# Turning the softmax weights ahead of the output projection, in a software pipeline of local attention layers

## The chip, the core and the metric

The program runs on one core of one Trainium2 chip. The metric is device microseconds of that core for one execution; the time of a kernel is the median of its runs. PE is TensorE (matmuls; PEld its weight loads), DVE is VectorE, ACT is ScalarE, POOL is GpSimd, SP is SyncE, which issues the transfers. Everything is in float32.

## The reference, cut to what matters

A gated stack of attention and feed-forward layers over x of shape (4, 256, 128). The change touches only the second part, six local layers, each of them attention and then a feed-forward block:

```python
def attn_layer(x, Wqkv, qs, ksc, Wo):       # 16 heads of 64
    q, k, v = jnp.split(x @ Wqkv, 3, -1)
    q, k = l2norm(q) * qs, l2norm(k) * ksc
    q = q * cos * scale + rotate_half(q) * sin * scale
    k = k * cos * inv + rotate_half(k) * sin * inv
    # windows of 32 queries, each against its own and the previous window's keys
    sim = jnp.where(mask, lowest, jnp.einsum('bhwie,bhwje->bhwij', bq, bk2) * QK_SCALE)
    out = jnp.einsum('bhwij,bhwje->bhwie', jax.nn.softmax(sim, -1), bv2)
    return out.reshape(b, n, INNER) @ Wo
for i in range(DEPTH):                      # 6
    x = attn_layer(shift_tokens(x), Wqkv[i], q_scale[i], k_scale[i], Wo[i]) + x
    x = ffn_layer(shift_tokens(x), ln_g[i], ln_b[i], W1[i], b1[i], W2[i], b2[i]) + x
```

Before these six layers stands a cross attention of 16 heads; behind them stand three more pairs of cross attention and feed-forward (the tail). Neither is touched.

## The kernel before, in words

The local layers are cut into 96 units: 6 layers, 4 batches, 2 halves of 128 tokens, 2 halves of the heads. Every engine runs the same loop over slots (`LOCAL_SLOTS`), and in slot s it works on several units at once, each at its own stage: unit s is multiplied out into queries, values and keys; unit s-2 (`TURN`) has its queries and keys turned (transposed through PE); unit s-3 (`SCORE`) is scored, masked and has its maxima taken; unit s-4 (`SOFT`) is exponentiated and summed; unit s-5 (`VALUE`) has its weights normalised, turned and multiplied with the values; unit s-6 (`OUT`) is projected and added to the residual stream. One batch is four units, so the feed-forward work of a batch falls once into every four slots: two gate products in slots that divide by four, a hidden product on PE in the next, the last hidden part on DVE in the one after. The order of the work is written out by hand; each engine takes its instructions in that order, and the engines wait for each other through semaphores (`e.wait_ge`).

The order in slot s, as far as the change and the prediction touch it:

- PE (`pe_local`): query product of s (L616), turned queries of s-2 (L645, four transposes), output projection of s-6 (L717, eight matmuls), the two gate products where there are any (L557, L558), value product (L636) and key product (L625) of s, turned weights of s-5 (L686, four transposes), scores of s-3 (L675, 64 entries), weighted values of s-5 (L702, 64 entries), the rest of the feed-forward, turned keys of s-2 (L653).
- ACT (`act_local`): squares of the queries of s (L765), exponentials of s-4 (L810), copies of the turned queries (L772 is the squares of the keys, L779 the copy of the values, L786 that of the queries), then the copy of the turned weights of s-5 (L817), of the turned keys (L795), of the weighted values (L825), then three small steps for the norms.
- DVE (`dve_local`): residual of s-6 (L947, L948, waits for the output projection), in one slot of four the last hidden part (L971), products of the queries of s with the rotary tables (L906 to L908), totals of s-4 (L936, L938), products of the keys of s (L906 to L908 again, wait for L772), mask of s-3 (L928) and its maxima (L930), two sums for the norms (L915, L916).
- POOL (`pool_local`): normalise s-5 (L1053), finish the keys of s-1 (L1027), normalise its queries (L1034), finish the queries of s (L1022), subtract the maxima of s-3 (L1047, waits for L930), normalise the keys of s-1 (L1041), and at the end of a layer eight small products for the next layer's rotary tables (L538).

The step that moves, with its waits:

```python
def pe_turn_weights(e, s, m, u):
    e.wait_ge(s["normalised"], u + 1)   # POOL, L1053, first of its slot
    if u:
        e.wait_ge(s["o_kept"], u)       # ACT, L825, of the slot before
```

Of the kernel before, what the change touches and what calls it, by code (L numbers as in the profile page):

```python
# [196 lines left out]
TURN, SCORE, SOFT, VALUE, OUT = 2, 3, 4, 5, 6  # L197
# [15 lines left out]
def ended(slot, lag):  # L213
    lb, rest = divmod(slot - lag, LAYER_UNITS)
    return lb if rest == 0 and 0 <= lb < DEPTH * B else None
# [17 lines left out]
def pe_ln_centre(e, s, m, bank, src):  # L233
    e.matmul(bank[:, 0:N], m.centre, src, start=True, stop=True, skip_group_check=True).then_inc(s["ln_centred"], 1)  # L234
# [27 lines left out]
def pe_ln4(e, s, m, first, bufs):  # L262
    for b in range(B):
        pe_ln_var(e, s, m, first + b, ln_views(bufs[b]), m.bank[2 * b])
# [277 lines left out]
def pe_centre(e, s, m, lb):  # L542
    e.wait_ge(s["y_added"], 4 * lb + 4)
    if lb:
        e.wait_ge(s["a01_done"], lb)
    pe_ln_centre(e, s, m, m.bank[FB], m.zs[lb % B])


def pe_var(e, s, m, lb):
    pe_ln_var(e, s, m, 2 * B + lb, ln_views(m.ln_local), m.bank[FB])  # L550


def pe_gates(e, s, m, lb):
    stage, b = home_of(lb)
    w1 = m.W(stage, "W1")
    e.wait_ge(s["xn_scaled"], lb + 1)
    e.matmul(m.bank[FB][:, 0:N], w1[:, FF:FF + P], m.xn[b], start=True, stop=True, skip_group_check=True)  # L557
    e.matmul(m.bank[FB][:, N:2 * N], w1[:, FF + P:FF + 2 * P], m.xn[b], start=True, stop=True,  # L558
             skip_group_check=True).then_inc(s["gate01_made"], 1)
# [42 lines left out]
def live(u):  # L602
    return 0 <= u < UNITS


def pe_query(e, s, m, u):
    lb, stage, b, t, half = unit_of(u)
    if t == 0 and half == 0:
        e.wait_ge(s["z_ready"], max(lb + 1, B))
        if b == 0 and stage % 2:  # L610
            e.wait_ge(s["slot1_loaded"], loaded(stage))
        if b == 0 and stage % 2 == 0:
            e.wait_ge(s["slot0_loaded"], loaded(stage))
    if u:
        e.wait_ge(s["q_products"], u)
    e.matmul(m.bank[QB], m.zs[b][:, t * P:(t + 1) * P], m.W(stage, "Wqkv")[:, half * BANK:(half + 1) * BANK], start=True,  # L616
             stop=True, skip_group_check=True).then_inc(s["q_made"], 1)


def pe_key(e, s, m, u):  # L620
    lb, stage, b, t, half = unit_of(u)
    at = INNER + half * BANK
    if u:
        e.wait_ge(s["k_products"], u)
    e.matmul(m.bank[KB], m.zs[b][:, t * P:(t + 1) * P], m.W(stage, "Wqkv")[:, at:at + BANK], start=True,  # L625
             stop=True, skip_group_check=True).then_inc(s["k_made"], 1)


def pe_value(e, s, m, u):
    lb, stage, b, t, half = unit_of(u)  # L630
    at = 2 * INNER + half * BANK
    if 0 < u <= VALUE:
        e.wait_ge(s["v_kept"], u)
    if u > VALUE:
        e.wait_ge(s["o_kept"], u - VALUE)
    e.matmul(m.bank[VB], m.zs[b][:, t * P:(t + 1) * P], m.W(stage, "Wqkv")[:, at:at + BANK], start=True,  # L636
             stop=True, skip_group_check=True).then_inc(s["v_made"], 1)


def pe_turn_query(e, s, m, u):  # L640
    e.wait_ge(s["q_rotated"], u + 1)
    if u:
        e.wait_ge(s["k_kept"], u)
    for r in range(UP):
        made = e.transpose(m.bank[TB][:, r * P:(r + 1) * P], m.rot_q[u % ROTS][:, r * P:(r + 1) * P], m.ident)  # L645
    made.then_inc(s["q_turned"], 1)
# [10 lines left out]
def pe_scores(e, s, m, u):  # L657
    lb, stage, b, t, half = unit_of(u)
    qT, kT = split(m.qT[u % 2], UP), split(m.kT[(lb % 2) * 2 + half], UP)
    e.wait_ge(s["k_kept"], u + 1)  # L660
    if u >= OUT - SCORE:
        e.wait_ge(s["y_added"], u - (OUT - SCORE) + 1)
    if u:
        e.wait_ge(s["masked"], u)
    opened, renewed = done_by(u + SCORE, HIDE), done_by(u + SCORE, RENEW)
    if opened:
        e.wait_ge(s["a2_done"], opened)
    if renewed:
        e.wait_ge(s["z_ready"], B + renewed)
    for r in range(UP):  # L670
        for i in range(4):
            for z in range(2):
                rows = slice(z * DH, (z + 1) * DH)
                at = t * P + i * WINDOW
                made = e.matmul(m.bank[S0 + z][i * WINDOW:(i + 1) * WINDOW, r * SPAN:(r + 1) * SPAN],  # L675
                                qT[rows, r, i * WINDOW:(i + 1) * WINDOW], kT[rows, r, at:at + SPAN], start=True,
                                stop=True, skip_group_check=True)
    made.then_inc(s["scored"], 1)


def pe_turn_weights(e, s, m, u):
    e.wait_ge(s["normalised"], u + 1)
    if u:
        e.wait_ge(s["o_kept"], u)
    for k in range(UP):
        made = e.transpose(m.bank[PB][:, k * P:(k + 1) * P], m.e[u % ES][:, k * P:(k + 1) * P], m.ident)  # L686
    made.then_inc(s["p_turned"], 1)


def pe_weighted(e, s, m, u):  # L690
    v, pT = m.v64[u % 6].rearrange("p (i k d) -> p i k d", i=4, k=UP), m.pT[u % 2]
    e.wait_ge(s["p_kept"], u + 1)
    e.wait_ge(s["v64_odd"] if u % 2 else s["v64_even"], windows_loaded(u))
    e.wait_ge(s["v_kept"], min(u + VALUE + 1, UNITS))
    for c in range(2):
        for i in range(4):
            for y in range(2):
                k = 2 * c + y
                at, to = k * P + i * WINDOW, c * P + i * WINDOW
                for x in range(2):  # L700
                    rows = slice(x * DH, (x + 1) * DH)
                    made = e.matmul(m.bank[PB if x else VB][y * DH:(y + 1) * DH, to:to + WINDOW], v[rows, i, k, :],  # L702
                                    pT[rows, at:at + WINDOW], start=True, stop=True, skip_group_check=True)
    made.then_inc(s["o_made"], 1)


def pe_out(e, s, m, u):
    lb, stage, b, t, half = unit_of(u)
    wo, oT = m.W(stage, "Wo"), m.oT[u % 2]
    e.wait_ge(s["o_kept"], u + 1)  # L710
    if u + OUT - SCORE > UNITS:
        e.wait_ge(s["y_added"], u)
    else:
        e.wait_ge(s["masked"], u + OUT - SCORE)
    for k in range(UP):
        c = half * UP + k
        made = e.matmul(m.bank[S0][:, N:N + P], wo[:, c * D:(c + 1) * D], oT[:, k * P:(k + 1) * P], start=(k == 0),  # L717
                        stop=(k == UP - 1), skip_group_check=True)
    made.then_inc(s["y_made"], 1)


def pe_local(e, s, m):
    e.wait_ge(s["x_done"], B)
    for b in range(B):
        pe_ln_centre(e, s, m, m.bank[2 * b], m.x[b])
    pe_ln4(e, s, m, B, m.ln_first)
    for slot in range(LOCAL_SLOTS):
        if live(slot):
            pe_query(e, s, m, slot)
        if live(slot - TURN):  # L730
            pe_turn_query(e, s, m, slot - TURN)
        if live(slot - OUT):
            pe_out(e, s, m, slot - OUT)
        if ended(slot, GATES) is not None:
            pe_gates(e, s, m, ended(slot, GATES))
        if live(slot):
            pe_value(e, s, m, slot)
            pe_key(e, s, m, slot)
        if ended(slot, CENTRE) is not None:
            pe_centre(e, s, m, ended(slot, CENTRE))  # L740
        if live(slot - VALUE):
            pe_turn_weights(e, s, m, slot - VALUE)
        if live(slot - SCORE):
            pe_scores(e, s, m, slot - SCORE)
        if live(slot - VALUE):
            pe_weighted(e, s, m, slot - VALUE)
        if ended(slot, VAR) is not None:
            pe_var(e, s, m, ended(slot, VAR))
        if ended(slot, OPEN) is not None:
            pe_hidden(e, s, m, ended(slot, OPEN))  # L750
        if ended(slot, LAST) is not None:
            pe_last_hidden(e, s, m, ended(slot, LAST), min(slot - SCORE + 1, UNITS))
        if ended(slot, GATE2) is not None:
            pe_last_gate(e, s, m, ended(slot, GATE2))
        if live(slot - TURN):
            pe_turn_key(e, s, m, slot - TURN)
        if ended(slot, MERGE) is not None:
            pe_ffn_out(e, s, m, ended(slot, MERGE), min(slot - SCORE + 1, UNITS))
# [1191 lines left out]
def build(nc, x_in, ctx_in, gates_in, const_in, packs_in, out):  # L1950
    with ExitStack() as stack:
# [4 lines left out]
        @block.tensor  # L1956
        def _(e):
            pe_cross0(e, s, m)
            pe_local(e, s, m)
            pe_tail(e, s, m)  # L1960
# [154 lines left out]
```

## Time and profile before

| | |
|---|---|
| median of three runs | 1402.86 us (1399.28 to 1403.01) |
| the profiled execution: its time, its span | 1402.63 us, 1400.8 us |
| PE busy, share of the span | 1272.3 us, 91% |
| DVE busy | 980.5 us, 70% |
| ACT busy | 934.2 us, 67% |
| POOL busy | 741.9 us, 53% |
| mean granted clock of PE | 0.963 of full speed |
| first query product of the local layers | 187.8 us from the span's start |
| last output projection of the local layers | 1030.8 us from the span's start |

Busy times are unions of an engine's instructions; the ends of PE's matmuls are modelled, so its share is an upper reading. A granted clock of 1.00 is the higher of PE's two levels (2.4 GHz), 0.50 the lower (1.2 GHz). In rows of the timeline the bracket at the end is the idle time of the engine just before the instruction, and what ended it.

### The profile page before, as it was taken

What the parts mean: (1) busy time and instruction counts of PE and PEld (TensorE: products, weight loads), DVE (VectorE), ACT (ScalarE), POOL (GpSimd) and SP (SyncE); (2) the same over time, 40 slices, a digit from 0 to 9 for tenths busy, and PEclk for the clock granted to TensorE, in tenths of its full rate; (3) what the DMA queues carried; (4) which work ended last, traced back from release to release, by engine and by line L of the source; (5) the groups of instructions that cost most, each with busy time, mean ns of one, the idle gap of its engine ahead of it and who ended that gap; (6) DMA issues with size and microseconds to landing.
All of it is one profiled execution on the core that took longest, in us unless ns stands there. A gap on an engine that the chain in (4) does not pass through costs nothing. (4 is left out here: it accounts for less than half of the span.)

```text
span 1400.8 us, 44886 instructions
## 1 busy us (share of the span) xinstructions
PE 1272.3 (91%) x17964; PEld 908.1 (65%) x17964; DVE 980.5 (70%) x2443; ACT 934.2 (67%) x2301; POOL 741.9 (53%) x749
## 2 busy tenths in 40 slices
PE   6999978999999999999999999999878898998767
PEld 4777635667776677677667676767657566775443
DVE  3666658888887888788778888888635524554657
ACT  5777745677776777777677777777546545644971
POOL 3444438887887787878687878777510001002100
PEclk9999989999999999999999999999889978999998
DMA  4000033222234223322332233223102000000000
GB/s 195 1 1 1 1 117 71 68 65 57 66 77 118 63 60 102 96 65 62 94 94 63 62 100 99 63 59 85 43 2 98 1 0 26 1 0 1 1 1 16
DMA packets 68319, 76.95 MB, mean 55 GB/s; under 512 B 14864, under 2 KB 62992, under 8 KB 67600
## 3 DMA queue, kind: packets, MB, share of 16 engines
q1 hardware_dynamic: 68112, 74.07, 19.9%
q8 instruction: 144, 2.36, 0.7%
q14 instruction: 63, 0.52, 0.1%
HBM read 26.31 MB, written 0.52 MB: 19 GB/s over the span
## 5 line engine op out<-in xcount | busy, mean ns | idle before, releaser
L1047 POOL TENSOR_TENSOR arena<-arena,small 128x512 f32<-128x512 f32 x96 | 100.1, 1043 | 155.6 <-DVE small L930 155.6
L795 ACT ACTIVATE arena<-banks 128x512 f32<-128x512 f32 x96 | 57.4, 598 | 147.2 <-PE banks L653 146.9
L906 DVE TENSOR_TENSOR arena<-banks,rotary 128x512 f32<-128x512 f32 x192 | 131.7, 686 | 31.6 <-ACT arena L765 18.2
L1022 POOL TENSOR_TENSOR arena<-arena 128x512 f32<-128x512 f32 x96 | 122.6, 1277 | 38.4 <-DVE arena L908 38.4
L702 PE MATMUL banks<-arena 64*64 64x32 f32 x6144 | 114.3, 222 | 18.7 <-issue 10.5
L1027 POOL TENSOR_TENSOR arena<-arena 128x512 f32<-128x512 f32 x96 | 122.6, 1277 | 2.1 <-DVE arena L908 2.1
L702 PEld LDWEIGHTS banks<-arena 64*64 64x64 f32 x6144 | 101.8, 136 | 29.3 <-ACT arena L817 12.5
L503 POOL TENSOR_TENSOR arena<-arena,small 128x512 f32<-128x512 f32 x64 | 66.5, 1040 | 87.0 <-DVE small L437 87.0
L616 PE MATMUL banks<-slot,z 128*128 128x512 f32 x192 | 102.5, 616 | 6.9 <-DVE z L996 3.4
L717 PE MATMUL banks<-arena,slot 128*128 128x128 f32 x768 | 106.0, 282 | 2.1 <-ACT arena L825 1.9
L1034 POOL TENSOR_TENSOR arena<-arena,small 128x512 f32<-128x512 f32 x96 | 100.4, 1046 | 1.4 <-ACT small L805 1.4
L1053 POOL TENSOR_TENSOR arena<-arena,small 128x512 f32<-128x512 f32 x96 | 100.0, 1042 | 0.9 <-DVE small L938 0.9
L636 PE MATMUL banks<-slot,z 128*128 128x512 f32 x192 | 100.5, 606 | 0.0
L1041 POOL TENSOR_TENSOR arena<-arena,small 128x512 f32<-128x512 f32 x96 | 100.0, 1042 | 0.0
L625 PE MATMUL banks<-slot,z 128*128 128x512 f32 x192 | 99.5, 600 | 0.3 <-DVE arena L908 0.3
L717 PEld LDWEIGHTS banks<-arena,slot 128*128 128x128 f32 x768 | 95.2, 195 | 3.7 <-ACT arena L825 3.1
L645 PEld LDWEIGHTS banks<-constants,arena 128*128 128x128 f32 x384 | 44.0, 145 | 73.2 <-issue 73.1
L947 DVE TENSOR_TENSOR z<-z,banks 64x128 f32<-64x128 f32 x96 | 26.6, 277 | 92.1 <-PE banks L717 92.1
L383 ACT ACTIVATE arena<-arena,small 128x256 f32<-128x256 f32 x128 | 63.7, 500 | 39.8 <-DVE small L466 39.8
L675 PE MATMUL banks<-arena 64*32 64x64 f32 x6144 | 83.6, 225 | 1.0 <-DVE arena L971 0.5
L675 PEld LDWEIGHTS banks<-arena 64*32 64x32 f32 x6144 | 68.2, 106 | 18.6 <-issue 18.5
L908 DVE TENSOR_TENSOR arena<-banks,rotary 128x256 f32<-128x256 f32 x192 | 79.6, 414 | 0.0
(311 smaller groups left out, 3341.0 us busy)
## 6 DMA issues: line engine op xcount, KB each, us to landing
arena<-arena SPq DMA_DIRECT2D x576, 64.0 KB
slot<-in_pack_dram SPq DMA_DIRECT2D x28, 339.5 KB
arena<-arena SPq DMA_DIRECT2D x288, 32.0 KB
slot<-in_pack_dram SPq DMA_DIRECT2D x2, 2713.5 KB
slot<-in_pack_dram SPq DMA_DIRECT2D x1, 3333.0 KB
slot<-in_pack_dram SPq DMA_DIRECT2D x1, 2316.5 KB
slot<-in_pack_dram SPq DMA_DIRECT2D x4, 337.0 KB
slot<-in_pack_dram SPq DMA_DIRECT2D x7, 158.0 KB
```

The lines of the kernel that those rows point to most:

```text
L616: e.matmul(m.bank[QB], m.zs[b][:, t * P:(t + 1) * P], m.W(stage, "Wqkv")[:, half * BANK:(half + 1) * BANK], start=True, stop=True, skip_gr ...
L636: e.matmul(m.bank[VB], m.zs[b][:, t * P:(t + 1) * P], m.W(stage, "Wqkv")[:, at:at + BANK], start=True, stop=True, skip_group_check=True).t ...
L675: made = e.matmul(m.bank[S0 + z][i * WINDOW:(i + 1) * WINDOW, r * SPAN:(r + 1) * SPAN], qT[rows, r, i * WINDOW:(i + 1) * WINDOW], kT[rows, ...
L702: made = e.matmul(m.bank[PB if x else VB][y * DH:(y + 1) * DH, to:to + WINDOW], v[rows, i, k, :], pT[rows, at:at + WINDOW], start=True, st ...
L717: made = e.matmul(m.bank[S0][:, N:N + P], wo[:, c * D:(c + 1) * D], oT[:, k * P:(k + 1) * P], start=(k == 0), stop=(k == UP - 1), skip_gro ...
L906: e.tensor_tensor(rot, made, cos, ALU.mult)
L1022: e.tensor_tensor(m.rot_q[u % ROTS], m.rot_q[u % ROTS], m.sin_q[u % 2], ALU.add).then_inc(s["q_added"], 1)
L1027: e.tensor_tensor(m.rot_k[u % ROTS], m.rot_k[u % ROTS], m.sin_k[u % 2], ALU.add).then_inc(s["k_added"], 1)
L1034: e.tensor_tensor(q, q, stretch(m.local_small[u % 4][:, 0:UH], DH), ALU.mult).then_inc(s["q_rotated"], 1)
L1041: e.tensor_tensor(k, k, stretch(m.local_small[u % 4][:, UH:2 * UH], DH), ALU.mult).then_inc(s["k_rotated"], 1)
L1047: e.tensor_tensor(p, p, stretch(m.local_small[u % 4][:, 16:24], SPAN), ALU.subtract).then_inc(s["lowered"], 1)
L1053: e.tensor_tensor(p, p, stretch(m.local_small[u % 4][:, 32:40], SPAN), ALU.mult).then_inc(s["normalised"], 1)
```

## The change

In PE's slot, the turned weights of unit s-5 are issued directly behind the turned queries of unit s-2, so ahead of the output projection of s-6, the gate products, the value and key products of s and the centring matmul. They keep their waits. Nothing else moves, on PE or on another engine; the step issues four transposes and no transfer.

```diff
         if live(slot - TURN):
             pe_turn_query(e, s, m, slot - TURN)
+        if live(slot - VALUE):
+            pe_turn_weights(e, s, m, slot - VALUE)
         if live(slot - OUT):
             pe_out(e, s, m, slot - OUT)
         if ended(slot, GATES) is not None:
@@
         if ended(slot, CENTRE) is not None:
             pe_centre(e, s, m, ended(slot, CENTRE))
-        if live(slot - VALUE):
-            pe_turn_weights(e, s, m, slot - VALUE)
         if live(slot - SCORE):
             pe_scores(e, s, m, slot - SCORE)
```

## Rows read from the trace of the kernel before

**Rows 1.** Busy time in the local layers; last columns: granted clock, transfers.

```profile
231.00:995.00 764.00, 734.51 (x14323) 531.91 (x14322) 635.60 (x1386) 563.82 (x1199) 607.35 (x601) 1.00 0.31 77
```

**Rows 2.** Waits, whole span: us in total, times, longest.

```profile
PE banks L686 <- POOL arena L1053: 7.1, 6, 1.8
```

**Rows 3.** Timeline of PE, slots 39 and 40: start, length.

```profile
505.15 0.60 PE L645 MATMUL banks<-constants,arena 128*128 128x128 f32 x4
...
512.04 0.63 PE L645 MATMUL banks<-constants,arena 128*128 128x128 f32 x4
512.51 1.09 PE L717 MATMUL banks<-arena,slot 128*128 128x128 f32 x8
513.43 0.60 PE L557 MATMUL banks<-xn,slot 128*128 128x256 f32 x2
...
514.30 1.02 PE L636 MATMUL banks<-slot,z 128*128 128x512 f32 x2
...
516.02 0.60 PE L686 MATMUL banks<-constants,arena 128*128 128x128 f32 x4
```

**Rows 4.** Timeline of DVE and POOL, slot 39 into slot 40.

```profile
506.75 0.27 DVE L947 TENSOR_TENSOR z<-z,banks 64x128 f32<-64x128 f32 x1
...
509.45 0.68 DVE L906 TENSOR_TENSOR arena<-banks,rotary 128x512 f32<-128x512 f32 x1
...
512.20 1.04 POOL L1047 TENSOR_TENSOR arena<-arena,small 128x512 f32<-128x512 f32 x1 [1.60 <-DVE small L930]
...
513.20 1.04 POOL L1041 TENSOR_TENSOR arena<-arena,small 128x512 f32<-128x512 f32 x1
...
513.63 0.28 DVE L947 TENSOR_TENSOR z<-z,banks 64x128 f32<-64x128 f32 x1 [0.33 <-PE banks L717]
...
514.20 1.04 POOL L1053 TENSOR_TENSOR arena<-arena,small 128x512 f32<-128x512 f32 x1
...
516.85 0.69 DVE L906 TENSOR_TENSOR arena<-banks,rotary 128x512 f32<-128x512 f32 x1
```

**Rows 5.** First and last of 91 residual steps of DVE, 90 slots apart.

```profile
229.83 0.28 DVE L947 TENSOR_TENSOR z<-z,banks 64x128 f32<-64x128 f32 x1 [0.64 <-PE banks L717]
...
995.63 0.27 DVE L947 TENSOR_TENSOR z<-z,banks 64x128 f32<-64x128 f32 x1
```

**Rows 6.** Timeline of DVE, a slot with the last hidden part.

```profile
531.44 0.48 DVE L971 SCALAR_TENSOR_TENSOR arena<-banks,slot,arena 85x256 f32<-85x256 f32 x1
531.84 0.68 DVE L906 TENSOR_TENSOR arena<-banks,rotary 128x512 f32<-128x512 f32 x1
```

**Rows 7.** Timeline of POOL, the end of a layer.

```profile
581.93 2.07 POOL L538 TENSOR_TENSOR rotary<-constants,slot 128x64 f32<-128x64 f32 x8
583.96 1.04 POOL L1053 TENSOR_TENSOR arena<-arena,small 128x512 f32<-128x512 f32 x1
```

**Rows 8.** Timeline of PE: three stalls, and two steps at the lower clock.

```profile
223.80 0.66 PE L686 MATMUL banks<-constants,arena 128*128 128x128 f32 x4 [1.50 <-POOL arena L1053]
...
442.21 0.63 PE L653 MATMUL banks<-constants,arena 128*128 128x128 f32 x4 [1.81 <-issue]
...
997.71 0.66 PE L686 MATMUL banks<-constants,arena 128*128 128x128 f32 x4 [1.75 <-POOL arena L1053]
...
1003.72 1.09 PE L645 MATMUL banks<-constants,arena 128*128 128x128 f32 x4 [0.78 <-ACT arena L795]
...
1004.60 1.91 PE L717 MATMUL banks<-arena,slot 128*128 128x128 f32 x8
```

**Rows 9.** Granted clock (third number from the end) behind those stalls.

```profile
223.80:227.40 3.60, 3.11 (x137) 2.74 (x138) 3.53 (x10) 1.88 (x4) 3.41 (x3) 1.00 0.26 58
...
442.30:445.90 3.60, 3.60 (x14) 2.42 (x15) 0.72 (x2) 2.96 (x8) 3.60 (x10) 0.56 0.34 81
...
997.70:1006.50 8.80, 8.02 (x151) 6.97 (x152) 1.76 (x4) 3.79 (x8) 5.22 (x5) 0.58 0.01 2
...
1003.72:1006.52 2.80, 2.80 (x13) 2.80 (x14) 0.00 (x0) 1.72 (x4) 0.00 (x0) 0.50 0.00 0
```

## The prediction

> **What bounds the kernel now.** I read four views, in this order. First the busy times in the local layers [rows 1]: PE is busy in 734.5 of 764.0 us there, 96%, at the full granted clock, and no other engine is above 84% (DVE 635.6). So PE's own work sets the pace of a slot. Then the waits: the step that is to move stands behind POOL for 7.1 us in the whole span [rows 2]; where it is issued now, its input is nearly always there. Third, the timeline of two slots on PE [rows 3] and of the same two on DVE and POOL [rows 4]. It answers the question on which all hangs: when is the input of the turned weights ready, against the place to which they move? In slot 40 the turned queries start at 512.04 and the next step at 512.51, which is when the moved step would be next. POOL's normalisation, which it waits for, starts at 514.20 and ends at 515.24. So the moved step would stand for 2.7 us, and PE takes its work in order: output projection, gates, values and keys stand behind it. Last, the pace of the slots: the residual step of DVE starts at 229.83 in slot 6 and at 995.63 in slot 96 [rows 5], 765.8 us for 90 slots, 8.51 us each. With 96% busy that is 8.18 us of PE work per slot.
>
> **The chain that the change closes.** The stall isn't just added once, because what it waits for hangs on what it holds up. In order: PE's output projection releases DVE's residual step (at 513.63, after an idle of 0.33 us that the projection ended) [rows 4]. DVE takes its slot in order from there: residual, query products, totals, key products, mask, maxima. The maxima release POOL's subtraction (512.20, after 1.60 us of idle that DVE ended), then POOL normalises the keys (513.20) and, first in its next slot, the weights (514.20 to 515.24). Before the change the projection did not wait for these weights, so this loop was open. Now it is closed: normalisation, turned weights, projection, residual, DVE's slot, three POOL steps, next normalisation. The slot can't be shorter than the sum around it.
>
> **The sum at full clock.** From the residual step of slot 39 (506.75) to the end of the normalisation in slot 40 (515.24) pass 8.49 us, with DVE and POOL working back to back in the parts that count [rows 4]. From the start of four transposes to the residual step behind the eight matmuls of the projection pass 513.63 - 512.04 = 1.59 us [rows 3, 4]; the turned weights are four transposes of the same size (0.60 against 0.63 us), so I take that length for them too. The handover from POOL to PE I estimate at 0.05, as near as the projection's end and the residual are (0.03). A plain slot is then 8.49 + 1.59 + 0.05 = 10.13 us.
>
> Two extras in every four slots lie on this loop. The last hidden part on DVE takes 531.84 - 531.44 = 0.40 us [rows 6] between residual and query products. In a gate slot values and keys come later by 514.30 - 513.43 = 0.87 us [rows 3]; the key products of DVE then start 516.85 - 513.63 = 3.22 us behind the residual, against 509.45 - 506.75 = 2.70 in slot 39 [rows 4], so 0.52. The rest of the feed-forward lies outside the loop, on engines that will now have idle time. Four slots: 4 x 10.13 + 0.40 + 0.52 = 41.44 us; 90 slots are 22.5 such groups, 932.4 us. At the end of five layers POOL builds the next tables between the keys and the normalisation, 583.96 - 581.93 = 2.03 us [rows 7], 10.2 us together. That makes 942.6 against 765.8: **+176.8 us**. The first six slots and the last few, where no queries or keys are made, I leave as they are.
>
> What the change saves is nothing: the transposes cost the same at either place, no instruction or transfer goes away, and ACT's copy of the turned weights still stands behind its squares of the keys in ACT's order, so the weighted values don't come earlier. SP's transfers of the values start when the values are copied, five slots before they are used; a longer slot gives them more time, not less.
>
> **The clock.** PE's work of 8.18 us in a mean slot of 10.36 leaves 8.7 us of idle in four slots. A slot without feed-forward work takes 512.04 - 505.15 = 6.89 us on PE [rows 3], so 3.24 of it fall there; a gate slot (10.65 us, with 0.87 and some 0.4 more of gate work) has 2.5, the other two 1.5 each. About 0.5 of each lies ahead of the weighted values, whose copy comes behind the keys' squares; so the moved step stands 2.7, 2.0, 1.0 and 1.0 us. Behind stalls of 1.75 and 1.81 us the granted clock fell to means of 0.58 and 0.56, behind one of 1.50 it stayed at 1.00 [rows 8, 9]. The first two stalls are on the falling side, the others not. At the lower level transposes and projection took from 1003.72 to 1006.51, 2.79 us [rows 8], at a granted 0.50 [rows 9], against 1.56 at full clock (512.04 to 513.60): 1.23 more, on the loop. In the gate slot slower gates, values and keys lie on it too; I take 1.5 (estimate). As 1.50 and 1.75 are close, I let 4 in 5 of the long stalls and 3 in 5 of the next have their fall: 0.8 x 1.5 (the gate slot stands behind the longest) + 0.6 x 1.23 = 1.9 in four slots, **44 us** in 22.5 groups. Bounds: none falls, 0; all four do, 90 x 1.23 + 22.5 x 0.27 = 117 us.
>
> Here the Trainium skill has a rule of its own (TensorE: Matmul & The Clock Gate, section "Why this matters for your kernels"): it warns of idle gaps between bursts of matmuls, but only of gaps longer than any that I find at the moved step. By that rule the clock term would be 0 and the time 1579 us, the second case below. The trace does not agree: 1.75 us of idle was enough [rows 8, 9].
>
> Sum: the profiled execution took 1402.63 us, 0.2 below the median of the three runs; 1402.63 + 176.8 + 44 = 1623 us.
>
> **Rivals.**
> (a) Forecast, the closed loop with some of the stalls followed by the lower clock: 1623 us (1590 to 1665). Chance 0.66.
> (b) The loop closes, but the clock stays up, since stalls fall where they don't count: 1579 us. Only the closeness of 1.50 to 1.75 speaks for it. Chance 0.16.
> (c) Every stall is followed by the lower clock, or the slower PE makes the scores late for DVE's mask too: 1402.6 + 176.8 + 117 = 1696 us. For it: a slower PE lengthens the slot, which keeps the stalls long. Against it: it also fills them. Chance 0.11.
> (d) The stall is paid but only partly comes round: PE stays the bound with half of slot 40's 2.7 us added to each slot, 90 x 1.35 = 122, so 1524 us. It needs DVE to work ahead of the residual; its order doesn't allow it. Chance 0.04.
> (e) Not slower: POOL and DVE have slack, run ahead, and have the weights ready when PE comes. That decides from a chain of at most 8.51 - 1.64 = 6.87 us between residual and normalisation; then the time is 1403 us. Rows 4 show 8.49, made of DVE and POOL instructions that the change does not shorten. Chance 0.03.
> That the step doesn't get issued at its new place is excluded by PE's fixed order.
>
> **How the numbers follow.** The time is that of (a), 1623. A range from 1572 to 1690 holds (a) and (b) and part of (c); below it lie (d) and (e), above it the rest of (c). Slower by over 0.3% (4 us, about what a measurement of this kernel can tell from no change) are (a) to (d): 0.97. Of (e) I give 0.02 to no change and 0.01 to faster.
>
> **What would show it.** PE's wait L686 on L1053 grows from 7.1 us to some 120 to 180 us and comes at most slots. The residual steps lie 10.1 to 11.5 us apart, a plain slot at full clock 10.1. From residual to normalisation stay 8.5 us. DVE's wait at L947 for L717 grows to over 200 us, as DVE's work per slot stays. PE's share falls to about 80%, and the granted clock in the local layers from 1.00 to about 0.95. The tail keeps its length. The prediction is wrong if L686 finds its input ready, if the loop from residual to normalisation is shorter than 8 us, or if the clock stays at 1.00 (then 1579).

## The result, and the profile after

The changed kernel takes 1611.8 us (median of 6 runs, 1604.7 to 1618.7) against 1398.7 us for the kernel before (6 runs): ratio 1.151, 95% interval 1.147 to 1.156. It is slower by 213 us; the prediction said 220, with 1572 to 1690 us as its range. The profiled execution took 1609.8 us with a span of 1608.0.

First the page of the kernel after: busy times, and the groups whose idle time grew most (count, then busy us and mean ns, then idle us just before them and its releaser).

```profile
PE 1314.6 (82%) x17964; PEld 912.4 (57%) x17964; DVE 981.7 (61%) x2443; ACT 945.3 (59%) x2301; POOL 743.4 (46%) x749
...
L1047 POOL TENSOR_TENSOR arena<-arena,small 128x512 f32<-128x512 f32 x96 | 100.1, 1043 | 240.4 <-DVE small L930 240.4
L947 DVE TENSOR_TENSOR z<-z,banks 64x128 f32<-64x128 f32 x96 | 26.8, 279 | 291.8 <-PE banks L717 291.8
L779 ACT ACTIVATE arena<-banks 128x512 f32<-128x512 f32 x96 | 57.3, 597 | 185.0 <-PE banks L636 185.0
L1022 POOL TENSOR_TENSOR arena<-arena 128x512 f32<-128x512 f32 x96 | 122.1, 1272 | 154.5 <-DVE arena L908 154.5
L686 PE MATMUL banks<-constants,arena 128*128 128x128 f32 x384 | 66.3, 298 | 154.1 <-POOL arena L1053 152.8
```

Every engine but PE is busy for the same time as before to within about 11 us, and the instruction counts are the same; most of the 207 us that the span grew by are idle time. PE is busy for 42 us more with the same instructions, and only a part of that is the lower clock (below): in the slots at a full granted clock, too, PE's busy time is 0.2 to 0.5 us longer than before (a plain slot has a median of 7.08 us against 6.81), about 26 us in all. That part is most likely how busy time is counted: the record of a step overlaps the next one (four transposes take 0.63 us, and the next step starts 0.47 behind their start [rows 3]), and counts in full where PE stands behind it. And the idle time is spread round a ring: PE waits for POOL (L686 on L1053), DVE for PE (L947 on L717), POOL for DVE (L1047 on L930); ACT, beside it, waits for PE's late value products (L779 on L636). No engine is the bound any more. PE's wait at the moved step was 7.1 us at 6 places [rows 2] and is now 152.8 us at 90:

```profile
PE banks L686 <- POOL arena L1053: 152.8, 90, 4.7
```

The slots show the ring closed. PE's timeline of the kernel after, from slot 37 to slot 39, beside that of DVE and POOL:

```profile
562.52 0.66 PE L686 MATMUL banks<-constants,arena 128*128 128x128 f32 x4 [1.76 <-POOL arena L1053]
563.01 1.06 PE L717 MATMUL banks<-arena,slot 128*128 128x128 f32 x8
...
572.66 0.66 PE L686 MATMUL banks<-constants,arena 128*128 128x128 f32 x4 [0.82 <-POOL arena L1053]
...
583.18 0.66 PE L686 MATMUL banks<-constants,arena 128*128 128x128 f32 x4 [0.98 <-POOL arena L1053]
```

```profile
564.11 0.28 DVE L947 TENSOR_TENSOR z<-z,banks 64x128 f32<-64x128 f32 x1 [3.58 <-PE banks L717]
...
568.80 0.69 DVE L930 TENSOR_REDUCE small<-arena 128x8 f32<-128x512 f32 x1
...
574.25 0.28 DVE L947 TENSOR_TENSOR z<-z,banks 64x128 f32<-64x128 f32 x1 [2.79 <-PE banks L717]
```

```profile
569.57 1.04 POOL L1047 TENSOR_TENSOR arena<-arena,small 128x512 f32<-128x512 f32 x1 [2.14 <-DVE small L930]
570.57 1.04 POOL L1041 TENSOR_TENSOR arena<-arena,small 128x512 f32<-128x512 f32 x1
571.57 1.04 POOL L1053 TENSOR_TENSOR arena<-arena,small 128x512 f32<-128x512 f32 x1
```

Follow one turn: the turned weights start at 562.52, the projection at 563.01, the residual step at 564.11 (1.59 behind the turned weights). DVE's maxima end at 569.49, POOL subtracts, normalises the keys and then the weights, which end at 572.61: 8.50 us behind the residual step. The next turned weights start 0.05 later, at 572.66: a turn of 10.14 us, where 10.13 was worked out from [rows 3, 4]. The turn to 583.18 has the last hidden part on DVE and takes 10.52 (10.53 worked out).

The whole stretch answers to [rows 5]: residual steps of slots 6 and 96, and the local layers by windows.

```profile
232.41 0.28 DVE L947 TENSOR_TENSOR z<-z,banks 64x128 f32<-64x128 f32 x1 [3.58 <-PE banks L717]
...
1193.99 0.28 DVE L947 TENSOR_TENSOR z<-z,banks 64x128 f32<-64x128 f32 x1 [4.09 <-PE banks L717]
```

```profile
232.00:1194.00 962.00, 774.39 (x14329) 536.10 (x14328) 638.42 (x1390) 575.70 (x1203) 612.36 (x603) 0.98 0.25 61
```

90 slots take 961.6 us against 765.8, 195.8 more. PE is busy for 80% of it, not 96% [rows 1]. Outside the 90 slots the span is 646.4 us against 635.0: 2.6 more ahead of slot 6 (the first residual step starts at 232.41, not 229.83) and 8.8 behind slot 96. 195.8 + 11.4 = 207.2 is what the two profiled executions differ by.

### The profile page after: what moved, and what is told of

It reads as the page before. It is cut to its first block and busy times, and to the rows that moved or that the text cites. A ratio compares the mean times of both kernels' runs of the same rounds, so it can differ in the third digit from the quotient of the medians.

```text
span 1608.0 us, 44886 instructions
## 1 busy us (share of the span) xinstructions
PE 1314.6 (82%) x17964; PEld 912.4 (57%) x17964; DVE 981.7 (61%) x2443; ACT 945.3 (59%) x2301; POOL 743.4 (46%) x749
## 5 line engine op out<-in xcount | busy, mean ns | idle before, releaser
L1047 POOL TENSOR_TENSOR arena<-arena,small 128x512 f32<-128x512 f32 x96 | 100.1, 1043 | 240.4 <-DVE small L930 240.4
L947 DVE TENSOR_TENSOR z<-z,banks 64x128 f32<-64x128 f32 x96 | 26.8, 279 | 291.8 <-PE banks L717 291.8
L686 PE MATMUL banks<-constants,arena 128*128 128x128 f32 x384 | 66.3, 298 | 154.1 <-POOL arena L1053 152.8
L779 ACT ACTIVATE arena<-banks 128x512 f32<-128x512 f32 x96 | 57.3, 597 | 185.0 <-PE banks L636 185.0
L906 DVE TENSOR_TENSOR arena<-banks,rotary 128x512 f32<-128x512 f32 x192 | 131.6, 685 | 33.6 <-ACT arena L772 21.9
L702 PE MATMUL banks<-arena 64*64 64x32 f32 x6144 | 113.8, 221 | 39.0 <-ACT arena L817 26.7
L795 ACT ACTIVATE arena<-banks 128x512 f32<-128x512 f32 x96 | 57.4, 598 | 149.0 <-PE banks L653 148.8
L686 PEld LDWEIGHTS banks<-constants,arena 128*128 128x128 f32 x384 | 42.5, 147 | 176.4 <-POOL arena L1053 174.7
L702 PEld LDWEIGHTS banks<-arena 64*64 64x64 f32 x6144 | 101.4, 135 | 55.5 <-ACT arena L817 37.8
L717 PE MATMUL banks<-arena,slot 128*128 128x128 f32 x768 | 109.8, 290 | 0.1
L636 PE MATMUL banks<-slot,z 128*128 128x512 f32 x192 | 103.5, 622 | 0.0
L675 PEld LDWEIGHTS banks<-arena 64*32 64x32 f32 x6144 | 67.2, 105 | 63.9 <-issue 63.9
L717 PEld LDWEIGHTS banks<-arena,slot 128*128 128x128 f32 x768 | 101.0, 205 | 0.6 <-ACT arena L825 0.6
L1053 POOL TENSOR_TENSOR arena<-arena,small 128x512 f32<-128x512 f32 x96 | 100.0, 1041 | 0.9 <-DVE small L938 0.9
```

What stands on the lines that cost most here:

```text
L906: e.tensor_tensor(rot, made, cos, ALU.mult)
L1047: e.tensor_tensor(p, p, stretch(m.local_small[u % 4][:, 16:24], SPAN), ALU.subtract).then_inc(s["lowered"], 1)
L1053: e.tensor_tensor(p, p, stretch(m.local_small[u % 4][:, 32:40], SPAN), ALU.mult).then_inc(s["normalised"], 1)
```

## The experiments

Each ran against the kernel before on the same chip. "After" is the changed kernel; the names begin with a for edits of the changed kernel, with b for edits of the one before, with ao for a third place of the step. Where only one run is named, the time is that of one profiled execution.

**The ring made shorter by a known step (a_keys_first).** POOL's two steps change places:

```diff
+            pool_norm_key(e, s, m, slot - 1)   # behind pool_norm_query
         if live(slot):
             pool_add_query(e, s, m, slot)
         if live(slot - SCORE):
             pool_lower(e, s, m, slot - SCORE)
-        if live(slot - 1):
-            pool_norm_key(e, s, m, slot - 1)
```

> The changed kernel, with POOL normalising the keys (L1041) ahead of subtracting the maxima instead of behind it; same work, one POOL step less between maxima and normalised weights. Closed loop: the loop is shorter by one such step, 1.00 us from start to start, so a plain slot takes 9.1 in place of 10.1 us and 90 slots lose 90 us, and a few falls of the clock fewer: 1500 to 1525 us. Rival, the late projection and late value and key products cost by themselves (PE's order, not POOL's normalisation, sets the slot): unchanged, 1605 to 1620 us.

One run: 1524.2 us, against 1609.8. The 90 slots take 873.0 us, 88.6 less, for 90 steps of 1.00 us taken out of the ring. PE's wait at the step falls from 152.8 to

```profile
PE banks L686 <- POOL arena L1053: 66.7, 52, 3.6
```

PE's order is that of the changed kernel, and the work of all engines is the same. So POOL's steps between the maxima and the normalised weights are on the ring, with their full length, and the rival falls.

**The ring cut (a_early), and the same edit without the change (b_early).** POOL normalises a unit's weights one slot earlier, in its idle time ahead of the subtraction:

```diff
-        if live(slot - VALUE):
-            pool_normalise(e, s, m, slot - VALUE)   # first in the slot
+        if live(slot - SOFT):
+            pool_normalise(e, s, m, slot - SOFT)    # ahead of pool_lower
```

> The changed kernel, with POOL normalising the weights one slot earlier, in the idle time ahead of subtracting the maxima; the turned weights stay ahead of the projection. Closed loop: the loop is cut, the turned weights find their input ready, the slot goes back to PE's work: 1390 to 1410 us, and PE's wait of L686 on L1053 is under 10 us. Rival, the late projection and late products cost by themselves: still above 1500 us.

> Control: the kernel before with the same earlier normalisation. Closed loop: POOL's place mattered for 7 us of waits only, 1390 to 1403 us, no change to 0.6% faster. Rival, the earlier normalisation is a gain of its own that would hide a cost of the new place: under 1385 us, and clearly below the changed kernel with the same edit.

a_early: 1440.6 us, ratio to before 1.028 (1.026 to 1.031). The wait at L686 is gone from the 90 slots (one of 2.72 us is left behind them), and 171 of the 213 us with it. But 1390 to 1410 was expected: some 40 us of the new place are not the ring's. b_early: 1394.7 us, ratio 0.996 (0.994 to 0.999), a gain of 0.4%, as the control allowed; it is the fastest version of all. So a_early is 46 us above its own control. Of PE's waits over the whole span, the longest of those that lie in the local layers, first of a_early and then of b_early:

```profile
PE banks L702 <- ACT arena L817: 32.1, 69, 2.0
...
PE banks L702 <- issue: 16.7, 15, 2.2
```

```profile
PE banks L702 <- ACT arena L817: 17.4, 25, 3.7
```

In the kernel before, turned weights and scores lie between the key product and the weighted values (L702), and ACT's squares of the keys and its copy mostly fit in. With the step ahead, ACT still copies behind those squares, and only the scores lie between the key product and L702: PE stands at 69 slots in place of 25. The line with "issue" is of stops for which the profile names no releaser; b_early has 4.3 us of them at 7 places (last section).

**The rest of a_early (a_early_copy, ao_early, ao_early_copy).** Two edits, alone and together: ACT's copy ahead of its copy of the values and the squares of the keys (`act_weights` moved up two steps), and the turned weights directly behind the projection instead of ahead of it.

> The changed kernel with the earlier normalisation, and ACT's copy of the turned weights moved ahead of its copy of the values and its squares of the keys. Theory: with the loop cut, what is left of the cost (1440.6 against 1394.7) is PE standing 0.4 us a slot for that copy, which ACT keeps behind the squares of the keys; the wait of L702 on L817 goes, 1390 to 1412 us. Rival, the rest of the cost is another wait or the later projection: 1430 to 1450.

> The earlier normalisation, and the turned weights directly behind the output projection (so ahead of gates, values and keys). It tells what the 40 us are that the changed kernel with the earlier normalisation still costs over the kernel before with it (medians of the four kinds of slot 0.45, 0.22, 0.35 and 0.43 us longer). Reading one: in the two kinds without hidden products PE stands at L702 for ACT's copy, which no place ahead of the keys mends; in the other two the projection and so DVE's mask are late, which the feed-forward's last steps on PE wait for in the same slot. Then this kernel keeps the first two and loses the other two: about 22.5 x 0.9 = 20 us over the 1394.7 of the kernel before with the same edit, 1408 to 1425. Rival, the late projection makes it all: 1390 to 1405. Rival, the late values and keys make it all: 1430 to 1445.

> The same with ACT's copy of the turned weights ahead of its copy of the values and its squares of the keys. Reading one: the standing at L702 goes too, but DVE's key products come 0.6 us later behind the squares, and with them the mask in the two kinds of slot whose feed-forward steps wait for it: 1395 to 1425. Rival, late values and keys make it all: 1430 to 1450.

All with the early normalisation. The lengths are medians over the slots of a kind, worked out from the starts of PE's query products; kind 0 has the gate products, 1 and 2 have hidden products and the merge on PE, 3 is plain.

| | time, us | ratio (interval) | kinds 0, 1, 2, 3, us |
|---|---|---|---|
| b_early (old place) | 1394.7 | 0.996 (0.994 to 0.999) | 8.26, 8.53, 9.55, 6.81 |
| a_early (ahead of the projection) | 1440.6 | 1.028 (1.026 to 1.031) | 8.71, 8.75, 9.90, 7.24 |
| a_early_copy | 1435.6 | 1.024 (1.017 to 1.030) | 8.26, 9.31, 9.88, 6.80 |
| ao_early (behind the projection) | 1417.8 | 1.011 (1.006 to 1.017) | 8.70, 8.73, 9.57, 7.24 |
| ao_early_copy | 1407.1 | 1.003 (1.000 to 1.007) | 8.24, 9.01, 9.58, 6.79 |

a_early_copy missed its expectation of 1390 to 1412, and its trace shows why: kinds 0 and 3 are back at the control's length, as the copy was their whole cost, while kind 1 got longer by 0.56. Of that, 0.14 lies at L702, which now stands for ACT's copy of the values (L779), and most of the rest ahead of the last hidden product (L583), which waits for DVE's mask; the keys' squares and with them DVE's key products and mask now come later. The two ao kernels came out as reading one had it, 1417.8 and 1407.1. With the projection back ahead of the step, kind 2 loses its 0.33 us; there the feed-forward's merge on PE (L592) waits for DVE's mask of the same slot, which follows the projection through the residual step. Kind 1's 0.20 stayed with the projection on time, so the reading had that part wrong; it is ACT's copy too: PE's median stand at L702 in kind 1 is 0.18 us in b_early and 0.39 in a_early and ao_early. What is left of the change, ring aside, is therefore two small costs: ACT's copy in three kinds of slot (0.43 to 0.45 us in two, 0.2 in the third), and in kind 2 the late mask. The four medians make 22.5 x 1.45 = 33 of the 40.0 us that a_early's 90 slots take over b_early's (797.2 against 757.2); of the rest, only the stops without a releaser stand out, 14.7 us of them in these slots against 2.6. Nothing beats the old place.

**Values and keys held up, the projection not (a_behind_out).** On the changed kernel, without the early normalisation:

```diff
-        if live(slot - VALUE):
-            pe_turn_weights(e, s, m, slot - VALUE)
         if live(slot - OUT):
             pe_out(e, s, m, slot - OUT)
+        if live(slot - VALUE):
+            pe_turn_weights(e, s, m, slot - VALUE)
```

> The turned weights directly behind the output projection, still ahead of gates, values and keys. Closed loop: the projection is free, but keys are still held up, and DVE's key products wait for them. Loop: turned weights and value product 0.47 + 0.86, key product 1.02, ACT's squares 0.62, then 5.79 us from key products to the end of the normalisation, and two handovers: 8.8 us, in a gate slot 9.7; four slots 36.3, 22.5 groups and tables 827 us in place of 961.6: 1465 to 1490 us. Rival one, only what stands on PE counts, and values and keys stand as before: 1600 or more. Rival two, the projection was the whole loop: 1400 us.

One run: 1491.3 us, 1.3 above the expected 1465 to 1490; the 90 slots take 846.3 us, where 827 was worked out. More than half of the change's cost goes when only the projection is put ahead of the wait, and the rest goes round through the keys: DVE's products stand for ACT's squares of the keys 79.0 us in place of 21.9, PE at the step 62.5 us at 50 places.

```profile
DVE arena L906 <- ACT arena L772: 79.0, 46, 4.5
...
PE banks L686 <- POOL arena L1053: 62.5, 50, 4.7
```

**The projection late by itself (b_out_late).** On the kernel before, the projection goes from behind the turned queries to behind the key product; the turned weights keep their place.

> The kernel before with only the output projection moved, from behind the turned queries to behind the key product; the turned weights keep their old place. The projection and DVE's residual step come 1.7 us later, more than the change made them by its own length, but do not stand behind POOL in the same slot. Closed loop: the loop then goes round once in two slots (8.7 us from residual to normalisation, 8.3 us of PE's work to the next projection), 34 us in four slots, as before: 1395 to 1425 us. Rival, a later residual step costs by itself: 90 x 1.7 us more, about 1550.

1557.2 us, ratio 1.112 (1.103 to 1.121): the rival's figure, far from the 1395 to 1425 that my loop over two slots gave. PE's waits, longest first:

```profile
PE banks L702 <- issue: 47.6, 28, 2.5
PE banks L686 <- POOL arena L1053: 23.2, 23, 2.5
...
PE banks L702 <- ACT arena L817: 17.8, 29, 0.8
PE banks L675 <- issue: 11.7, 39, 0.6
PE banks L675 <- DVE arena L971: 11.3, 22, 0.5
PE banks L592 <- DVE arena L928: 9.8, 13, 0.8
```

```profile
235.60:1141.80 906.20, 778.66 (x14324) 558.77 (x14322) 637.53 (x1389) 559.04 (x1195) 606.93 (x599) 0.96 0.26 65
```

The 90 slots take 906.2 us, 140.4 more than before. PE is busy for 42.6 us more of them than before (778.7 against 736.1 over the same 90 slots), at a mean granted clock of 0.96, and idle for 98 more. The idle time is in many places. About 35 us of it are stops inside the weighted values for which the profile names no releaser (44.5 us in the 90 slots against 9.3). About 22 us lie ahead of the scores (L675), which by the kernel's code wait for the residual step of the same slot and, where it falls, for the last hidden part (L971). Some 14 are feed-forward steps that wait for the mask (L592 and L583 on L928), 16 POOL at the turned weights, 10 ACT's copy at L702. My sum for this kernel had only the first ring in it. So a late residual step does cost by itself here, but the run does not price it alone: the wait of the scores comes from this place of the projection, close ahead of them (1.3 us in the whole span of the changed kernel, where values and keys lie between), and the stops without a releaser are not shown to be the residual's doing. How much of the 140 us each wait is worth was not tried.

**The clock by itself (a_fill, a_fill_all).** PE gets more transposes of the identity, in time in which it stood. The edit sits ahead of the moved step; a_fill has twelve throughout.

```diff
+        if slot % 4 == 0 and live(slot) and live(slot - VALUE):
+            e.wait_ge(s["k_products"], slot)
+            for _ in range(30 if slot % 16 == 0 else 12):
+                e.transpose(m.bank[KB][:, 0:P], m.ident, m.ident)
         if live(slot - VALUE):
             pe_turn_weights(e, s, m, slot - VALUE)
```

> The changed kernel, with twelve more transposes of the identity (about 1.3 us at full clock, to a bank that PE overwrites next) ahead of the turned weights in slots that divide by four, where PE stands longest (2.5 us); they add work that the reference does not have. Closed loop with a clock term: PE works in time in which it stood, the stall there falls to about 1.2 us, no stall of this kind is followed by the lower clock, and the 19 us that the 90 slots take beyond the full-clock sum of 942.6 go away: 1583 to 1600 us, local layers at a granted clock of 1.00. Rival, PE's work sets the slot: 23 x 1.3 = 30 us more, 1635 to 1650. Rival, closed loop without a clock term: unchanged, 1605 to 1618.

> As the fill before (twelve transposes in slots that divide by four), with thirty in the first slot of a layer, where POOL's table products make PE stand 4.6 us. Clock theory: no stall is followed by the lower clock in the local layers, 90 slots take 941 to 946 us (961.6 without fill, 951.8 with the smaller one): 1583 to 1600 us. Rival, the 19 us beyond the full-clock sum are not the clock's: 90 slots stay at 951 or above.

a_fill: 1607.9 us, ratio 1.148 (1.145 to 1.151), not to be told from the changed kernel, so above the 1583 to 1600 expected and where the rival without a clock term had it; its 90 slots take 951.8 us. It leaves stalls of 3.3 us at four starts of a layer, each followed by the lower clock; apart from the two ends of the 90 slots, no other stall is. a_fill_all fills those too. a_fill_all: 1598.3 us, ratio 1.140 (1.132 to 1.148), and 947.2 us for 90 slots, 14.4 less than without the fill, with more work on PE; that rival had 951 or above:

```profile
232.60:1179.80 947.20, 798.25 (x14679) 563.42 (x14679) 637.74 (x1390) 575.65 (x1203) 612.83 (x603) 0.99 0.25 62
```

PE is busy for 24 us more than in the changed kernel (798.3 against 774.4), and the slots are shorter: PE's work does not set them, and most of the 19 us beyond the full-clock sum of 942.6 are the clock's. 941 to 946 was expected; at a mean granted clock of 0.99 three stretches at the lower level are left, two of them at the ends. Of the total time the two runs settle only that the effect is about 1%: their intervals just overlap.

## Why the prediction was right, point by point

**The ring and its full-clock sum: right, to 0.1%.** Four turns were to take 10.13, 10.53, 10.13 and 10.65 us; the commonest turns of the kernel after are 10.14, 10.53, 10.14 and 10.64. That the ring sets the time is shown by a_keys_first (88.6 us less for 90 steps of 1.00) and by a_early (its wait and 171 us gone with the ring cut). The forecast case (a) is the one that came.

**The clock term: right in kind, over by more than half.** The step had 44 us; measured, the 90 slots are 961.6 - 942.6 = 19 us above the full-clock sum. The stalls came out as worked out: 2.7, 2.0, 1.0 and 1.0 us were forecast, and 2.56, 1.76, 0.82 and 0.98 are the commonest. The failing part is how often a stall is followed by the lower clock. I put the first two on the falling side and gave 4 in 5 of the longest and 3 in 5 of the next. Of 22 slots of kind 0 from slot 8 on, nine lost time at the lower clock: all five at the start of a layer, where PE stands 3.75 to 4.6 us because of POOL's table products, but only four others; of the 22 stalls of kind 1 (most of them 1.76 us, the length that the prediction read as enough) none did. Equal stalls go both ways. Here are two of 2.56 us in the kernel after, and the granted clock (third number from the end) of the 3.6 us behind each:

```profile
463.92 0.66 PE L686 MATMUL banks<-constants,arena 128*128 128x128 f32 x4 [2.56 <-POOL arena L1053]
...
474.56 0.66 PE L686 MATMUL banks<-constants,arena 128*128 128x128 f32 x4 [1.67 <-POOL arena L1053]
...
894.40 0.66 PE L686 MATMUL banks<-constants,arena 128*128 128x128 f32 x4 [2.56 <-POOL arena L1053]
```

```profile
463.85:467.45 3.60, 3.53 (x19) 2.72 (x20) 1.90 (x6) 0.72 (x3) 2.24 (x3) 1.00 0.71 217
894.40:898.00 3.60, 3.60 (x17) 3.06 (x18) 1.95 (x6) 0.43 (x1) 2.17 (x2) 0.69 0.15 37
```

Behind the first the next turned weights come 10.64 us later, behind the second 12.33 us later (at 906.73): 1.7 us for the lower clock in a gate slot, where I took 1.5. The other three of 2.56 us cost the same, the five at the start of a layer 1.5 to 3.0 us each; against the commonest turn of 10.64 the nine turns are 17.4 us longer together, nearly all of the 19. So the price was about right in a common gate slot and too low at two layer starts (3.0 and 2.9), and the count was far too high.

The Trainium skill, which the prediction weighed against the rows (TensorE: Matmul & The Clock Gate, section "Why this matters for your kernels"), warns only of idle gaps longer than the stalls that were forecast, and so would have put the term at 0 and the time at 1579: too low. The trace agrees with it at the five stalls of 3.75 to 4.6 us, which are of the length that it warns of and which the prediction's clock term did not have, and not at the four of 2.56 us.

**What was left at zero: 11.4 us.** I took the stretches outside the 90 slots as unchanged; they are 2.6 and 8.8 us longer. 176.8 + 19 + 11.4 = 207 us is the profiled difference; the two misses of the sum, 25 too many and 11 too few, partly cancel, and so far it is luck that 220 lies so near to 213. The 8.8 us are not shown to be the change's. Here is the stretch behind slot 96 in the kernels before and after and in b_early, which differs from the kernel before only in POOL's order in the local slots:

```profile
995.63:1400.80 405.17, 334.49 (x2176) 236.84 (x2174) 206.08 (x519) 220.02 (x642) 32.02 (x36) 0.90 0.04 13
...
1193.99:1608.00 414.01, 342.11 (x2174) 239.45 (x2173) 205.84 (x518) 218.42 (x636) 27.84 (x32) 0.86 0.04 13
...
985.10:1401.40 416.30, 345.77 (x2176) 240.09 (x2174) 205.51 (x519) 220.96 (x642) 31.13 (x35) 0.84 0.04 13
```

Without the change, too, it took 11.1 us longer in that execution, at a lower granted clock (0.84 against 0.90).

**The shape.** L686's wait was to be 120 to 180 us (152.8), DVE's at L947 over 200 (291.8), PE's share about 80% (82% of the span), residual to normalisation 8.5 us (8.50). The granted clock of the local layers was to fall to 0.95 and fell only to 0.98, the same miss as above. Of the tail I said that it keeps its length; the 8.8 us at the end do not speak against it (above).

**What the prediction did not see.** It said that ACT's order keeps the weighted values from coming earlier, and put about 0.5 us of each slot's idle time ahead of them. That was right (0.39 us at 69 slots, 26.7 us at L702 in the changed kernel, where the ring hides it), but it is also a cost of the new place, which a_early shows: 32.1 us there, where nothing hides it. And it took the ring for the only cost of a late projection; a_early, ao_early and b_out_late show that DVE's residual step, and with it the mask, carries other waits of PE.

## What to carry to other kernels

Before moving a step ahead of others in an engine's fixed order, follow its input back through the other engines: if that chain starts from one of the steps that are now behind it, the wait is no stall that is paid once but a ring, and its length, read off one slot of the trace, is the new period. To test such a reading, take a step of known length out of the ring without touching the engine that stands: the period should shorten by just that length. Cut the ring afterwards with work that another engine can do earlier, and compare with the same cut on the old order; here the cut alone, without the move, was the only gain (0.4%).

## What the runs showed of the hardware

Two stalls of TensorE of the same length (2.56 us) in the same place of the loop were followed once by a granted clock of 1.00 and once by 0.69. Of the twelve such stalls in gate slots four were followed by the lower clock. The idle time just before a step does not decide it alone; the runs do not show what else does.

In b_out_late, PE stopped 28 times inside the 64 entries of the weighted values, 47.6 us in all, with no releaser in the profile; in the kernel before it did so 13 times, 10.5 us. The programs have the same number of instructions. The stops that are longer than 0.6 us lie at about multiples of 125 matmuls from each other (neighbours are 124 to 1125 apart), so they come at fixed places of the program. Here are the longest of them and a line of the DMA queues of the same run (packets, MB, share of the engines):

```profile
320.14 0.77 PE L702 MATMUL banks<-arena 64*64 64x32 f32 x36 [2.48 <-issue]
...
q8 instruction: 144, 2.36, 0.6%
```

The queue q8 moves packets of a kind that the profile calls instruction, 144 in a run, one for every 125 of the 17964 matmuls. Each of the 28 stops, and each of the 13 in the kernel before, ends 2.2 to 3.1 us behind the start of such a packet and 1.1 to 1.6 us behind its end, though a packet comes only every 8 us or so (115 in the 906 us). So the stops are most likely PE standing for its own next instructions. That is read from where they lie; why this order of the program has more of them no run tests.
